# When the layer-2 weights are loaded and split, one more idle matmul, and new places in tile 0 of a DLRM tower

## The edit

The first piece of `w1` is issued when the first chunk's gathers have landed, and the second no longer waits for `w0`. Eight idle matmuls stand ahead of the gathers in place of seven. ScalarE makes the high parts of pieces 2 and 3 before the first group, VectorE the low part of piece 2 before the first group and those of pieces 3 and 4 at the places of groups 0 and 2, and GpSimd makes the low part of piece 5. Group 1 of tile 0 passes to ScalarE and group 2 to VectorE, and some places of chunk 1, 3 and 4 work, gathers, diagonals and one sum move by one or two groups.

```diff
--- before.py
+++ after.py
@@ -54,7 +54,7 @@
 GROUPS = (F0 + 3) // 4
 ALL_GROUPS = TILES * GROUPS
 FIELDS = [(4 * g, min(4 * g + 4, F0)) for g in range(GROUPS)]
-OWNERS = ('AVAVAAVVAA', 'AAVVAVAVAA', 'AAAVAVAVAA', 'AAVVAVAVAV', 'AVAVAAVVAV', 'VAAVAAAVVA', 'AVVAAVAVAV',
+OWNERS = ('AAVVAAVVAA', 'AAVVAVAVAA', 'AAAVAVAVAA', 'AAVVAVAVAV', 'AVAVAAVVAV', 'VAAVAAAVVA', 'AVVAAVAVAV',
           'AVAVAVAVAV')
 V_GROUPS = [[g for g in range(GROUPS) if o[g] == "V"] for o in OWNERS]
 A_GROUPS = [[g for g in range(GROUPS) if o[g] == "A"] for o in OWNERS]
@@ -62,37 +62,39 @@
 RING = 3
 
 W1_PIECES = ((0, 4), (4, 8), (8, 16), (16, 24), (24, 32), (32, F0))
-HIGH_AT = {2: 0, 3: 0, 4: 0, 5: 2}
-LOW_AT = {2: 0, 3: 2, 4: 2, 5: 4}
-
-
-ROWS_AT = {1: 1, 2: 9, 3: 27, 4: 48}
+
+HIGH_AT = {2: -1, 3: -1, 4: 2, 5: 3}
+LOW_AT = {2: -1, 3: 0, 4: 2}
+POOL_LOW_AT = {5: 1}
+
+
+ROWS_AT = {1: 1, 2: 9, 3: 27, 4: 49}
 SHIFT_AT = {1: (3, 3), 2: (12, 13, 13, 14), 3: (31, 31, 33, 34), 4: (51, 51, 54, 54)}
-COLS_AT = {1: 4, 2: 11, 3: 34, 4: 51}
-Z_AT = {1: (4, 5), 2: (12, 12, 13, 14), 3: (32, 33, 33, 33), 4: (50, 53, 53, 53)}
-L1_AT = {1: (7, 7, 7, 8, 8, 8, 8), 2: (13, 13, 14, 14, 15, 15, 17), 3: (33, 33, 34, 34, 35, 36, 37), 4: (52, 53, 54,
+COLS_AT = {1: 4, 2: 11, 3: 34, 4: 50}
+Z_AT = {1: (4, 6), 2: (12, 12, 13, 14), 3: (32, 33, 33, 33), 4: (50, 53, 53, 53)}
+L1_AT = {1: (7, 7, 7, 8, 8, 8, 8), 2: (13, 13, 14, 14, 15, 15, 17), 3: (33, 33, 34, 34, 35, 37, 37), 4: (52, 53, 54,
          54, 55, 56, 57)}
 
 
 
 LEFT = (0, 0, 0, 0, 0, 0, 0, 0)
 SUM_AT = (26, 34, 36, 45, 53, 66, 75, 80)
-S_AT = [28, 36, 41, 49, 60, 69, 78]
+S_AT = [28, 37, 41, 49, 60, 69, 78]
 
 
 
 FIRST_GATHERS = 6
-GATHER_GROUP = (1, 2, 5, 8, 9, 11, 13, 15, 17, 25, 29, 32, 35, 38, 39)
+GATHER_GROUP = (1, 1, 5, 7, 9, 11, 13, 15, 17, 25, 29, 32, 35, 38, 39)
 
 SUM_DELAY = (2, 0, 0, 0, 0, 0, 0, 0)
-DIAG_GROUP = (0, 9, 19, 29, 39, 45, 54, 60)
+DIAG_GROUP = (0, 9, 19, 29, 39, 45, 55, 61)
 
 HALF = BC // 2
 ROUNDS = (F0 + 3) // 4
 S_SPLIT = 4 * (ROUNDS // 2)
 X3_AT = (77, 78)
 
-WARM_UP = (7, 1, 0)
+WARM_UP = (8, 1, 0)
 H1_AHEAD = (2, 2, 1)
 
 SEL_A = 0
@@ -300,6 +302,7 @@
         ones_ready, ids_moved = sem("ones_ready"), sem("ids_moved")
         e_in = [sem(f"e_in{c}") for c in range(len(CHUNKS))]
         w0_ready, w1_hi_ready, w1_lo_ready = sem("w0_ready"), sem("w1_hi_ready"), sem("w1_lo_ready")
+        w1_lo_pool = sem("w1_lo_pool")
         a_done, a_ready, x0_hi_ready, x0_two_ready = sem("a_done"), sem("a_ready"), sem("x0_hi_ready"), sem("x0_two_ready")
         b_done = sem("b_done")
         z_ready, x1_step = sem("z_ready"), sem("x1_step")
@@ -338,13 +341,15 @@
             sp.dma_start(w0_raw[:, 1, :, :], w0b).then_inc(w0_in[1], 16)
             for p, (lo, hi) in enumerate(W1_PIECES):
 
-                if p == 1:
-                    sp.wait_ge(w0_in[p], 16)
+                if p == 0:
+
+                    sp.wait_ge(e_in[0], 16 * GATHERS[0])
                 elif p > 2:
                     sp.wait_ge(w1_in[p - 3], 16)
                 sp.dma_start(w1_raw[:, lo:hi, :], w1[:, lo:hi, :]).then_inc(w1_in[p], 16)
 
-            sp.wait_ge(w1_lo_ready, len(W1_PIECES))
+            sp.wait_ge(w1_lo_ready, len(W1_PIECES) - len(POOL_LOW_AT))
+            sp.wait_ge(w1_lo_pool, len(POOL_LOW_AT))
 
             sp.wait_ge(e_in[-1], 16 * GATHERS[-1])
             late_loads()
@@ -376,6 +381,12 @@
                     x0c[:, t, :].rearrange("p (a f) -> p a f", a=1).broadcast_to([128, TE, F0 + 1]),
                     mask.rearrange("p (b a) -> p b a", a=1).broadcast_to([128, TE, F0 + 1]),
                     ALU.mult).then_inc(diag_ready, 1)
+
+            def low_w1_part(p):
+                lo, hi = W1_PIECES[p]
+                pool.wait_ge(w1_hi_ready, p + 1)
+                nc.gpsimd.tensor_tensor(w1_lo[:, lo:hi, :], w1_raw[:, lo:hi, :], w1_hi[:, lo:hi, :].bitcast(fp32),
+                                        ALU.subtract).then_inc(w1_lo_pool, 1)
 
             def next_gather(q):
                 c = max(c for c in range(len(CHUNKS)) if GATHER_AT[c] <= q)
@@ -398,6 +409,9 @@
                         next_gather(FIRST_GATHERS + 3 + q)
                 if n in DIAG_GROUP:
                     diagonal(DIAG_GROUP.index(n))
+                for p in POOL_LOW_AT:
+                    if POOL_LOW_AT[p] == n:
+                        low_w1_part(p)
                 for t, k in sums_taken_up(n):
                     g = A_GROUPS[t][k]
                     i = ADDED[t].index(k)
@@ -455,6 +469,9 @@
             copy_x0c(0)
             high_w1(1)
             high_x1(0)
+            for p in HIGH_AT:
+                if HIGH_AT[p] < 0:
+                    high_w1(p)
             for n in range(ALL_GROUPS):
                 t, g = n // GROUPS, n % GROUPS
                 if g in A_GROUPS[t]:
@@ -576,6 +593,9 @@
             low_x1(0)
             sum_x1(0)
             low_w1(1)
+            for p in LOW_AT:
+                if LOW_AT[p] < 0:
+                    low_w1(p)
             for n in range(ALL_GROUPS):
                 t, g = n // GROUPS, n % GROUPS
                 for c in range(1, len(CHUNKS)):
@@ -677,7 +697,9 @@
                 if t == 0:
                     pe.wait_ge(w1_hi_ready, piece + 1)
                 nc.tensor.matmul(to, x1_hi[:, cols], w_high, start=True, stop=False)
-                if t == 0:
+                if t == 0 and piece in POOL_LOW_AT:
+                    pe.wait_ge(w1_lo_pool, list(POOL_LOW_AT).index(piece) + 1)
+                elif t == 0:
                     pe.wait_ge(w1_lo_ready, piece + 1)
                 nc.tensor.matmul(to, x1_hi[:, cols], w_low, start=False, stop=False)
                 if low_ready:
```

## The program it belongs to

```python
e = stack([tbl_i[ids[:, i]] for i in range(39)], axis=1)     # (512, 39, 16), gathered rows
x0 = xk = e
for W in (f0, f1, f2):                                       # 128 maps each
    z = einsum('bfd,bgd->bfgd', x0, xk).reshape(b, f * g, d)
    xk = einsum('bpd,pm->bmd', z, W)
    outs.append(xk)
z = sum(concatenate(outs, axis=1), axis=-1)                  # (512, 384)
h = concatenate([z, dense_ctx], axis=1)
h = maximum(h @ W_top1 + b_top1, 0)
h = maximum(h @ W_top2 + b_top2, 0)
y = h @ W_top3
```

## Where the time went without the edit

| | |
|---|---|
| time, median of 3 runs | 121.8 us (121.46 to 121.82) |
| profiled execution, its own time | 121.88 us |
| its span on the slowest core (core 3) | 120.1 us |
| spans of the eight cores | 112.0 to 120.1 us |
| mean granted TensorE clock of the eight cores | 0.901 (core 3) to 0.999 (core 1) |
| busy, core 3: PE / DVE / ACT / POOL | 112.7 / 71.1 / 66.3 / 70.1 us |
| the chain that ended last, by engine | PE 81%, ACT 6%, DMA 6% |
| idle matmuls ahead of the gathers, core 3 | 14 passes, 1.46 to 9.37 us |
| `w1` pieces of 512 KB, issue to landing | 4.9 us (median of 3) |

### One profiled run, no edit

The page is one execution under the profiler, slowest core; times in us unless marked ns, Lnnn a source line. Parts: engine busy times, 40 slices in busy tenths (PEclk is TensorE's granted clock), DMA queues, the critical chain, the costliest instruction groups (busy, mean ns, idle before and its releaser), DMA issues.

```text
span 120.1 us, 1953 instructions; the slowest of 8 cores (112.0 to 120.1 us)
## 1 busy us (share of the span) xinstructions
PE 112.7 (94%) x639; PEld 88.0 (73%) x639; DVE 71.1 (59%) x199; ACT 66.3 (55%) x213; POOL 70.1 (58%) x71
## 2 busy tenths in 40 slices
PE   5991998989999999999999999999999999999992
PEld 2430687758679788876888888888888887669981
DVE  1002370479944289517759985987577895966010
ACT  4020220496435903799894379777487799752020
POOL 1776330638278996799989879692176375471000
PEclk9999555555559999999999999999999999999999
DMA  2993498000000000000000000059893000000000
GB/s 37 175 241 85 105 371 296 3 3 0 8 3 0 8 5 3 3 3 0 7 1 5 3 3 3 3 173 353 371 402 81 3 0 0 0 5 0 5 0 0
DMA packets 3450, 8.29 MB, mean 69 GB/s; under 512 B 1151, under 2 KB 1976, under 8 KB 3312
## 3 DMA queue, kind: packets, MB, share of 16 engines
q1 hardware_dynamic: 2672, 7.98, 20.5%
q0 software_dynamic: 768, 0.18, 2.1%
HBM read 8.16 MB, written 0.00 MB: 68 GB/s over the span
## 4 chain that ended last, share of the span: by engine, by line
PE 81%; ACT 6%; DMA 6%; issue 2%; POOL 2%; DVE 1%; DVEq 0%; ACTq 0%
PE group_ps L679 16%; PE group_ps L682 15%; PE group_ps L685 14%; PE x_ps L667 12%; ACT parts L439 5%; DMA e_sb<-in_tables,rows_sb 4%; PE s_ps L704 4%; PE pair_ps L633 3%; PE turn_ps L657 2%; PE pair_ps L647 2%; PE pair_ps L712 2%; DMA ids_sb<-in_ids 2%; PE x_ps L712 2%; POOL e_sb L367 2%; PE group_ps L733 2%
## 5 line engine op out<-in xcount | busy, mean ns | idle before, releaser
L439 ACT ACTIVATE parts<-group_ps,x0c 128x128 f32<-128x128 f32 x176 | 49.4, 394 | 25.4 <-PE group_ps L685 24.8
L549 DVE SCALAR_TENSOR_TENSOR parts<-group_ps,x0c,parts 128x128 f32<-128x128 f32 x136 | 37.9, 344 | 12.8 <-PE group_ps L685 10.1
L408 POOL TENSOR_TENSOR parts<-parts 128x512 f32<-128x512 f32 x25 | 32.3, 1291 | 14.7 <-ACT parts L439 13.5
L679 PE MATMUL group_ps<-w_hi,x_hi 128*128 128x512 f32 x80 | 38.7, 484 | 0.5 <-ACT x_hi L429 0.4
L367 POOL DMA_INDIRECT e_sb<-in_tables,rows_sb x24 | 26.5, 1103 | 18.4 <-PE group_ps L685 7.5
L682 PE MATMUL group_ps<-w_lo,x_hi 128*128 128x512 f32 x80 | 33.0, 413 | 0.5 <-DVE w_lo L497 0.5
L685 PE MATMUL group_ps<-w_hi,x_lo 128*128 128x512 f32 x80 | 32.7, 408 | 0.0
L679 PEld LDWEIGHTS group_ps<-w_hi,x_hi 128*128 128x128 f32 x80 | 16.1, 201 | 5.6 <-ACT parts L439 1.2
L682 PEld LDWEIGHTS group_ps<-w_lo,x_hi 128*128 128x128 f32 x80 | 16.2, 202 | 3.7 <-DVE w_lo L497 1.2
L685 PEld LDWEIGHTS group_ps<-w_hi,x_lo 128*128 128x128 f32 x80 | 16.2, 202 | 3.3
L667 PE MATMUL x_ps<-z_sb,w_sb 117*128 117x256 f32 (+1 forms) x70 | 16.9, 370 | 0.0
(11 more groups left out here) (64 smaller groups left out, 85.5 us busy)
## 6 DMA issues: line engine op xcount, KB each, us to landing
w_raw<-in_w SPq DMA_DIRECT2D x1, 2496.0 KB
w_raw<-in_w SPq DMA_DIRECT2D x3, 512.0 KB, 4.9
wt_sb<-in_wt SPq DMA_DIRECT2D x1, 768.0 KB
w_raw<-in_w SPq DMA_DIRECT2D x2, 256.0 KB, 4.5
wt_sb<-in_wt SPq DMA_DIRECT2D x1, 512.0 KB
w_raw<-in_w SPq DMA_DIRECT2D x1, 448.0 KB
w_raw<-in_w0a SPq DMA_DIRECT2D x1, 409.5 KB
w_raw<-in_w0b SPq DMA_DIRECT2D x1, 409.5 KB
```

What stands on the lines that cost most here:

```text
L408: nc.gpsimd.tensor_tensor(place(t, 1), place(t, 1), place(t, k), ALU.add).then_inc(pool_sum, 1)
L439: last = nc.scalar.activation(field(t, k, j), by_two(bank[:, j * MAPS:(j + 1) * MAPS]), ACT.Copy, scale=x0c[:, t, lo + j:lo + j + 1])
L549: nc.vector.scalar_tensor_tensor(out=field(t, None, j), in0=by_two(group_ps[n % 4][:, j * MAPS:(j + 1) * MAPS]), scalar=x0c[:, t, lo + j:l ...
L679: nc.tensor.matmul(to, x1_hi[:, cols], w_high, start=True, stop=False)
```

## Expected

TensorE was taken to bound the kernel, the core longest at the lower clock being slowest. 112.0 less 1 (gathers) and about 1.2 (low part), near 110, plus 5 for the clock and 1.8 gave 116.8 us, range 112.6 to 120.6.

## Timing with the edit

Change in run time: -3.8%.

| | before | after |
|---|---|---|
| time, median of 10 runs | 121.79 us (120.61 to 122.15) | 117.07 us (116.74 to 117.70) |
| ratio | | 0.9619, 95% interval 0.9598 to 0.9640 |
| profiled execution: its own time, span of its slowest core | 121.88, 120.1 us | 117.10, 115.3 us |
| clock of the slowest core, all runs that list it | 0.900 to 0.928 | 0.956 to 0.970 |
| spans of cores at a clock of 0.995 or more, all runs that list them | 110.9 to 112.1 us | 110.5 to 112.6 us |

The ratio compares only runs in which neither die of the chip was over 1% longer than the other at a lower clock, and none over 1.5% above the fastest of its kernel (fast runs); medians and ranges take all runs.

What follows compares the result with a forecast made beforehand.

Steps and rivals of the forecast that it cites:

- Taking 256 KB of weights off the queues brings the gathers in 1.07 us earlier: Ahead of the first chunk's gathers: 256 KB of weights leave their way, about 1.07 us at 239 GB/s.
- The standstill shrinks to under 1 us and the clock falls later or not at all: TensorE's wait ahead of the first gathers on core 3: from some 2.75 us to under 1, clock falling later or never.
- The weights load mostly where they loaded before: Layer 2's weight loads: predicted to stay mostly at their old place in time, despite being issued behind the gathers.
- the wait for the low part, 1.24 us, goes: On the chain: pieces 2 and 3 have high and low parts made before they are wanted, saving 1.24 us.
- The way to the other side: Weights arrive late, ScalarE stands at piece 3 before the first group's scaling, every core's clock falls: 122.8 us; slower given 0.13.
- 110 at full clock: Span of a core that keeps its clock: 112.0 less 1 for the gathers and about 1.2 for the low part.
- 5 for the clock: Slowest core's loss to the lower clock, say 5 us, between core 2's 2.7 and core 3's 8.1 over core 1.
- The 1.8 us between span and time: Whole kernel: the profiled execution's own time exceeds its slowest core's span by 1.8 us, added to the span near 115.

## Review

### Why the prediction came out where it did

The main cause: the slowest of eight cores sets the time, and before the change it spent about 24 us at TensorE's lower clock (mean granted clock 0.901, span 120.1 us); after it, about 7 us (0.970, 115.3 us). Two things came together in the 24 us. TensorE stood still for 2.8 us ahead of the first gathers, and the clock fell just before 12 us; then it stayed down till about 35 us, through the work of tile 0 (the first of layer 2's eight tiles) as it was placed before. Taking away either is enough for the gain measured. Where the kernel before took 121.2 us, it took 117.45 us with only the loads' order and the eighth idle matmul changed, 116.18 us with only the owners and places of tile 0 changed, and 117.23 us with the eighth idle matmul alone. The loads' order alone was not enough every time: its six runs took 116.32 to 121.79 us. With tile 0 changed, the loads in their old order and the standstill made longer, up to 3.6 us, every core of the profile fell early, yet all were back by 24 us, and it took 116.83 us.

The gains do not add up: the loads' order and the eighth idle matmul took 3.8 us off, the edits in tile 0 5.0 us, and all of it together 4.7 us. In part they shorten the same stretch, and in part the late loads take some of it back. The eighth idle matmul and the edits in tile 0, with the loads in their old order, took 7.4 us off (121.66 to 114.24).

That the old tile 0 can keep the clock down is shown by these runs; how it does so is not. The waits for high and low parts do not account for it alone: on the slowest core before, TensorE waited only once more after 21 us, 0.46 us for a low part, and then worked at 0.50 for some 9 us without a wait. Two other cores of the same profile, which also fell before 15 us, were back before 24 us.

Point by point:

- **Taking 256 KB of weights off the queues brings the gathers in 1.07 us earlier: near, about 0.85 us.** TensorE waits for all three gathers of the first chunk. It took their rows up at a mean of 11.51 us on the eight cores before, and at 10.66 us with only the loads' order changed. The last landings in the trace are no measure of it: before, the last one recorded is at 10.41 us on core 1 and 11.07 on core 3, while TensorE, idle on both, took the rows up at 11.26 and 12.12 us. The Trainium skill ("DMA: Bandwidth & Descriptors", Queues, rings and completion order) says that a DMA engine takes turns between its queues packet by packet. By that, gathers on GpSimd's queue need not wait for all bytes on SyncE's; 0.85 us of the 1.07 that those bytes would take at 239 GB/s fits that, but does not test it.
- **The standstill shrinks to under 1 us and the clock falls later or not at all: right.** It was 0 to 0.6 us on the eight cores, and none fell before 21 us. The eighth idle matmul even overshoots: on core 3 the gathers had landed by 10.37 us and TensorE took them up at 11.30, when its idle matmuls were through.
- **The weights load mostly where they loaded before, and the wait for the low part, 1.24 us, goes: wrong.** This is the step that failed. The fourth piece of the weights landed at 19.64 us on the slowest core, ScalarE stood for it ahead of everything else, TensorE's waits for low parts remained (0.4 to 1.0 us), and a new wait of 1.3 to 2.5 us for the second chunk's shift operand `x_two` came in at 21 to 24 us. With only the loads put back in their old order, the changed kernel took 114.24 us and not 117.07. The prediction took the loads' place in time as unchanged; the late load costs about 2.8 us. The 1.24 us was also misread: it is the time that VectorE took to make a low part. TensorE's waits for low parts before were 0.5 us on the slowest core, and 1.2 us on core 1, from whose span the prediction took it off, so the size fits there by luck.
- **The way to the other side (late weights, ScalarE standing at the fourth piece, every core falling then; 122.8 us, given without a sum): its mechanism came, its time did not.** All eight cores of the profile fell between 21 and 26 us. But that late fall ended by about 30 us on most cores and cost the slowest some 3.5 us (115.3 against about 112 at full clock); what cost 8 us before (120.1 against 112.0) was falling early and staying down through tile 0.
- **The sum, 110 at full clock + 5 for the clock + 1.8 = 116.8 us: the total came (117.07), by luck, from two errors that cancel.** Cores that kept the clock took 110.5 to 112.6 us, some 2 us more than 110, and the slowest core lost some 3.5 us and not 5. With only the owners and places of tile 0 changed, such cores took 109.9 to 111.1 us, so 110 was in reach. With the eighth idle matmul as well and the loads in their old order, they took 109.9 to 112.3 us, so the late loads account for a part of the 2 us at most; the rest stays open. The 1.8 us between span and time held (117.10 against 115.3).

The Trainium skill ("TensorE: Matmul & The Clock Gate", Part 1) says that the gate has only two states, half and full rate. The windows agree: each plateau reads 0.50 or 1.00, and a number between them stands between two plateaus, in a window with a change inside. The same part says that the gate's window runs freely and does not start with the kernel. The trace before fits that: with the same program and longest standstills of 1.3 and 1.4 us ahead of the gathers, core 1 never fell and core 4 fell in the window from 12 us. No run here isolates it.

What stays open: which of the edits in tile 0 (owners, earlier parts, GpSimd's low part) shortens the stretch, and by what, was not taken apart. The second chunk's shift and turn, matmuls smaller than those of the groups, lie in the stretches that stayed at 0.50 without a wait and are one rival to the waits. Whether moving the fourth piece's high part behind the first scaling would make the late load harmless was not tried.

### What to carry to other kernels

When the cores of one program differ in span, look at the granted clock of each, window by window, before counting waits: here 24 us at the lower clock cost the slowest core 8 us, and TensorE's longest wait there was 2.8 us. What a gap costs depends on its own length less than on how long the clock stays down behind it, so look at both: here closing the gap and changing the work behind it each gave the gain. A stretch free of waits is not yet enough for a quick return. And when loads are put off to let another transfer through, follow the last of them to the engine that takes it in order: here it held up copies that had nothing to do with the weights.

### What the runs showed of the hardware

With the new places in tile 0, a standstill of 3.6 us cost no more in the end than one of 1.5 us: 114.2 and 114.3 us on the cores concerned, since both fell to 0.50 and came back between 23 and 25 us.

Matmuls without a wait do not bring a fallen clock back at once, and not always after the same time. It stayed at 0.50 for some 9 us of them on the slowest core before (26 to about 35 us) and for some 10 us on a core of the kernel with only the loads' order and the eighth idle matmul changed (21 to about 31 us). It came back after some 4 us of them (20 to 24 us) on a core with only tile 0 changed. What makes the difference was not taken apart.

One idle matmul of under 1 us, with nothing else changed, took 4 us off the time (121.2 to 117.23); in its profiled run seven of eight cores kept the full clock.
